# Token features of a second attention layer made channel-major, their norms taken by matmul, a longer ring for the softmax weights, and another order of work

### Which function is being tuned?

```python
def _L0_conv_ref(x, qkv_w, proj_w, proj_b):          # x: (16, 384, 32, 32), 12 heads of 32
    qkv = jnp.einsum('bnc,oc->bno', xt, qkv_w)
    attn = jax.nn.softmax(jnp.einsum('bhnd,bhmd->bhnm', q, k) * SCALE, axis=-1)
    out = jnp.einsum('bhnm,bhmd->bhnd', attn, v)
    out = jnp.einsum('bnc,oc->bno', out, proj_w) + proj_b

def _L1_conv_ref(x, Wf, bf, Wv, bv, Wp, bp, sim_alpha, sim_beta):   # 8 heads of 48, 4 quadrants, 16 centres
    v = jnp.einsum('bchw,dc->bdhw', x, Wv) + bv[None, :, None, None]
    f = jnp.einsum('bchw,dc->bdhw', x, Wf) + bf[None, :, None, None]
    centers = _adaptive_avg_pool(f, 4, 4)            # f, v split in heads and folded in quadrants
    vc = _adaptive_avg_pool(v, 4, 4)
    cen_n = cen / jnp.maximum(jnp.linalg.norm(cen, axis=-1, keepdims=True), EPS)
    tok_n = tok / jnp.maximum(jnp.linalg.norm(tok, axis=-1, keepdims=True), EPS)
    sim = jax.nn.sigmoid(sim_beta + sim_alpha * jnp.einsum('bmc,bnc->bmn', cen_n, tok_n))
    sim = sim * one_hot(argmax(sim over centres))
    agg = (jnp.einsum('bmn,bnc->bmc', sim, v2) + vc) / (sim.sum(-1, keepdims=True) + 1.0)
    out = jnp.einsum('bmn,bmc->bnc', sim, agg)
    out = jnp.einsum('bdhw,od->bohw', out, Wp) + bp[None, :, None, None]

x = x + _L0_conv_ref(_gn(x), ...)
x = x + _L1_conv_ref(_gn(x), ...)
```

### What was edited?

The features of a quadrant are made channel-major: `fa` holds channel chunks 0 and 1, `fb` chunk 2, each chunk 128 channels x 256 tokens. ScalarE writes each chunk twice from PSUM, with the bias added: once as it is (`ft`), once squared (`sqt`). The squared chunks go back through TensorE as the stationary operand against a 128x8 head mask (`nrm`), which gives the squared norms token-major; VectorE clips them. `num` multiplies `ft` with the block-diagonal centres `bdc` directly, so `G`, `gc`, the bias row of `f` and the bias row of `num` are gone. The centres are made channel-major in the same way (`cenT`, `cn`, `cb`). `prob` holds three steps and not two. `NUM_AT`, `VB_AT`, `VA_AT`, `PROJ_AT` and the places of the `qk` items are other steps than before.

```diff
--- before.py
+++ after.py
...
-VECTOR = ("max", "nm", "qk", "gs1", "gs2", "hs1", "hs2", "proj", "cen", "cenT", "gc", "num", "agg", "MT", "outa", "outb", "bw")
-SCALAR = ("den", "va", "vb", "v8", "vc", "f", "v", "G", "sT", "aT", "bT")
...
+VECTOR = ("max", "nm", "qk", "gs1", "gs2", "hs1", "hs2", "proj", "cn", "cb", "nrm", "num", "agg", "MT", "outa", "outb", "bw")
+SCALAR = ("den", "va", "vb", "v8", "vc", "cenT", "fa", "fb", "v", "sT", "aT", "bT")
...
-NUM_AT = (21, 27, 33, 39)
+NUM_AT = (20, 26, 32, 38)
 DEN_AT = (9, 17, 25, 33, 41, 1)
-VB_AT = (1, 2, 4, 6, 7, 8, 10, 12)
-VA_AT = (34, 36, 37, 38, 40, 42, 44, 46)
-PROJ_AT = (2, 4, 5, 6, 7, 8)
+VB_AT = (0, 1, 2, 3, 7, 9, 11, 13)
+VA_AT = (33, 39, 40, 43, 43, 45, 46, 46)
+PROJ_AT = (2, 3, 5, 6, 7, 8)
+QK_AT = {4: 3, 10: 0, 12: 1, 14: 2, 20: 3, 23: 0, 27: 1, 29: 2, 35: 3, 41: 0, 44: 1, 47: 2}
...
+    if S in QK_AT and (ahead1 if QK_AT[S] == 3 else ahead2):
+        out.append(("qk", QK_AT[S]))
...
-    fixed = {9: ("hs1 0",), 11: ("hs2 0",), 13: ("cen 0", "vc 0"), 14: ("f 0",), 15: ("f 1",), 16: ("v 0", "cenT 0"),
-             17: ("G 0",), 18: ("v 1", "gc 0", "G 1"), 20: ("G 2",)}
+    fixed = {9: ("hs1 0",), 11: ("hs2 0",), 13: ("cenT 0", "vc 0"), 15: ("cn 0",), 16: ("cb 0",)}
     out += [(x.split()[0], int(x.split()[1])) for x in fixed.get(S, ())]
     for q, n in enumerate(NUM_AT):
-        if q and S in (n - 5, n - 4):
-            out.append(("f", 2 * q + S - n + 5))
-        if q and S in (n - 1, n):
-            out.append(("v", 2 * q + S - n + 1))
-        out += [("num", q)] * (S == n) + [("agg", q), ("sT", q)] * (S == n + 4) + [("aT", q)] * (S == n + 5)
-        out += [("MT", q)] * (S == n + 6) + [("outa", q), ("outb", q)] * (S == n + 7)
+        out += [("fa", q)] * (S == n - 4) + [("fb", q)] * (S == n - 3) + [("nrm", q)] * (S == n - 2)
+        out += [("v", 2 * q)] * (S == n - (1 if q else 2)) + [("v", 2 * q + 1)] * (S == n - (0 if q else 1))
+        out += [("num", q)] * (S == n)
+        out += [("agg", q), ("sT", q)] * (S == n + 4) + [("aT", q)] * (S == n + 5)
+        out += [("MT", q)] * (S == n + 7) + [("outa", q), ("outb", q)] * (S == n + 8)
...
-        for k, n in ((2, 20), (0, 22), (1, 23)):
+        for k, n in ((2, 20), (0, 21), (1, 22)):
...
-            if q:
-                at[n - 5].append(("xn1", q))
+            at[n - 5].append(("xn1", q))
...
-        prob = sb("prob", [P, 4, N])
+        prob = sb("prob", [P, 6, N])
...
-                    elif kind in ("cen", "vc"):
+                    elif kind == "cenT":
                         pe.wait_ge(pxn_ready, win.count1(1, 1))
-                        w = wf if kind == "cen" else wv
+                        for d in range(KC):
+                            for k in range(KC):
+                                last = mm(out[:, 64 * d:64 * d + 64], wf[:, k, d * P:d * P + P], pxs[:, k, :],
+                                          start=(k == 0), stop=(k == KC - 1))
+                    elif kind == "cn":
+                        pe.wait_ge(freed_act, win.freed(win.number(("cenT", 0)))[1])
                         for k in range(KC):
-                            last = mm(out[0:64, 0:C], pxs[:, k, :], w[:, k, :], start=(k == 0), stop=(k == KC - 1))
-                    elif kind in ("f", "v"):
+                            last = mm(out[96:104, 0:64], mask_d[:, k, :], csqt[:, k, :], start=(k == 0), stop=(k == KC - 1))
+                    elif kind == "cb":
+                        pe.wait_ge(crn_ready, win.count1(1, 1))
+                        for k in range(KC):
+                            last = mm(out[:, 64 * k:64 * k + 64], mask_back[:, k, :], cn2[96:104, 1, :], start=True, stop=True)
+                    elif kind == "vc":
+                        for k in range(KC):
+                            last = mm(out[0:64, 0:C], pxs[:, k, :], wv[:, k, :], start=(k == 0), stop=(k == KC - 1))
+                    elif kind == "v":
                         q, hf = divmod(a, 2)
-                        pe.wait_ge(xn1_ready, win.count1(QUADS, q + 1))
-                        w = wf if kind == "f" else wv
                         for k in range(KC):
-                            last = mm(out[:, 0:C], xn1[:, k, hf * P:hf * P + P], w[:, k, :],
-                                      start=(k == 0), stop=(kind == "v" and k == KC - 1))
-                        if kind == "f":
-                            last = mm(out[:, 0:C], ks[96:99, 0, 0, 0:P], nmp[96:99, :, :].rearrange("p k n -> p (k n)"),
-                                      start=False, stop=True)
-                    elif kind == "cenT":
-                        pe.wait_ge(cen_ready, win.count1(1, 1))
-                        for k in range(KC):
-                            last = mm(out[:, 64 * k:64 * k + 64], cen[:, k * P:k * P + P], ident[0:64, 0:64],
-                                      start=True, stop=True)
-                    elif kind == "gc":
-                        pe.wait_ge(bd_ready, win.count1(1, 1))
-                        for k in range(KC):
-                            last = mm(out[96:97, :], bf_c[:, k:k + 1], bdc[:, k, :], start=(k == 0), stop=(k == KC - 1))
-                    elif kind == "G":
-                        pe.wait_ge(bd_ready, win.count1(1, 1))
-                        for k in range(KC):
-                            last = mm(out[:, :], wfn[:, k, a * P:a * P + P], bdc[:, k, :], start=(k == 0), stop=(k == KC - 1))
+                            last = mm(out[:, 0:C], xn1[:, k, hf * P:hf * P + P], wv[:, k, :], start=(k == 0), stop=(k == KC - 1))
+                    elif kind in ("fa", "fb"):
+                        if kind == "fa":
+                            pe.wait_ge(xn1_ready, win.count1(QUADS, a + 1))
+                        for e, d in enumerate((0, 1) if kind == "fa" else (2,)):
+                            for k in range(KC):
+                                last = mm(out[:, e * QT:e * QT + QT], wf[:, k, d * P:d * P + P], xn1[:, k, :],
+                                          start=(k == 0), stop=(k == KC - 1))
+                    elif kind == "nrm":
+                        pe.wait_ge(freed_act, win.freed(win.number(("fb", a)))[1])
+                        for hf in range(2):
+                            for k in range(KC):
+                                last = mm(out[:, HEADS1 * hf:HEADS1 * hf + HEADS1], sqt[:, k, hf * P:hf * P + P], mask_d[:, k, :],
+                                          start=(k == 0), stop=(k == KC - 1))
                     elif kind == "num":
                         if a == 0:
-                            pe.wait_ge(freed_act, win.freed(win.number(("G", 2)))[1])
-                            pe.wait_ge(freed_dve, win.freed(win.number(("gc", 0)))[1])
+                            pe.wait_ge(bd_ready, win.count1(1, 1))
                         for hf in range(2):
-                            o = out[:, hf * P:hf * P + P]
                             for k in range(KC):
-                                mm(o, xn1[:, k, hf * P:hf * P + P], gmat[:, k, a * P:a * P + P],
-                                   start=(k == 0), stop=False)
-                            last = mm(o, ones[96:97, :], gcr[:, a * P:a * P + P], start=False, stop=True)
+                                last = mm(out[:, hf * P:hf * P + P], ft[:, k, hf * P:hf * P + P], bdc[:, k, a * P:a * P + P],
+                                          start=(k == 0), stop=(k == KC - 1))
...
-                    elif kind == "f":
-                        if a > 1:
-                            act.wait_ge(sq_used, win.count1(8, a - 1))
-                        ins = nc.scalar.activation(sq[:, a % 2, :], out[:, 0:C], ACT.Square)
+                    elif kind == "cenT":
+                        for k in range(KC):
+                            c = out[:, 64 * k:64 * k + 64]
+                            nc.scalar.activation(cent[:, k, :], c, ACT.Identity, bias=bf_c[:, k:k + 1])
+                            ins = nc.scalar.activation(csqt[:, k, :], c, ACT.Square, bias=bf_c[:, k:k + 1])
+                    elif kind in ("fa", "fb"):
+                        if a and kind == "fa":
+                            act.wait_ge(work_ready, win.ready(win.number(("num", a - 1))))
+                        for e, k in enumerate((0, 1) if kind == "fa" else (2,)):
+                            c = out[:, e * QT:e * QT + QT]
+                            nc.scalar.activation(sqt[:, k, :], c, ACT.Square, bias=bf_c[:, k:k + 1])
+                            ins = nc.scalar.activation(ft[:, k, :], c, ACT.Identity, bias=bf_c[:, k:k + 1])
...
-                        ins = nc.scalar.activation(gmat[:, a, :], out[:, :], ACT.Copy)
...
-                            act.wait_ge(work_ready, win.ready(win.number(("num", a - 1))))
+                            act.wait_ge(work_ready, win.ready(win.number(("v", 2 * a - 1))))
...
-                    R = S - 2
+                    R = S - 3
                     act.wait_ge(score_ready, win.count(192, 4 * S + h + 1))
```

(99 more changed lines are left out.)

38 lines of the change are left out of this document (6 added, 32 removed).

### What did one profiled run look like?

The page is one execution under the profiler, slowest core; times in us unless marked ns, Lnnn a source line. Parts: engine busy times, 40 slices in busy tenths (PEclk is TensorE's granted clock), DMA queues, the critical chain, the costliest instruction groups (busy, mean ns, idle before and its releaser), DMA issues.

```text
span 5651.4 us, 82839 instructions
## 1 busy us (share of the span) xinstructions
PE 5215.6 (92%) x21593; PEld 2595.9 (46%) x21593; DVE 3483.5 (62%) x6014; ACT 2318.7 (41%) x4522; POOL 3495.7 (62%) x1572
## 2 busy tenths in 40 slices
PE   6899999999999999999999999999999999999987
PEld 3444544445444454544445444444444444445443
DVE  4765665656666566665666656566566665766643
ACT  1544444444443444434444344434444444444441
POOL 1876665666666566666666656666666665666671
PEclk8999999999999999999999999999999999999998
DMA  3211211212112111021110211112121211212100
GB/s 95 56 52 35 56 49 27 60 31 66 39 28 58 43 54 44 23 69 36 52 41 24 74 31 55 38 35 63 31 59 35 56 46 27 63 35 58 29 23 12
DMA packets 119004, 255.44 MB, mean 45 GB/s; under 512 B 35235, under 2 KB 40422, under 8 KB 118502
## 3 DMA queue, kind: packets, MB, share of 16 engines
q1 hardware_dynamic: 118502, 249.61, 16.3%
HBM read 71.74 MB, written 25.17 MB: 17 GB/s over the span
## 4 chain that ended last, share of the span: by engine, by line
PE 69%; DVE 16%; issue 8%; ACT 2%; SPq 1%; DMA 1%; POOL 1%; DVEq 1%; ACTq 0%; POOLq 0%
PE bank L480 9%; PE bank L617 9%; PE bank L674 9%; PE bank L473 9%; PE bank L689 9%; DVE mx L914 6%; PE bank L605 5%; PE bank L486 3%; PE bank L634 2%; PE bank L661 2%; PE bank L649 2%; DVE bdc L1089 1%; DVE rden L1111 1%; PE bank L642 1%; PE bank L665 1%
## 5 line engine op out<-in xcount | busy, mean ns | idle before, releaser
L1245 POOL TENSOR_TENSOR psums<-psums,prob 128x1024 f32<-128x1024 f32 x1152 | 2691.2, 2360 | 998.4 <-ACT prob L836 994.3
L914 DVE TENSOR_REDUCE mx<-bank 128x1 f32<-128x512 f32 x3072 | 2000.4, 677 | 917.4 <-PE bank L473 868.9
L836 ACT ACTIVATE prob<-bank 128x512 f32<-128x512 f32 x3072 | 1604.6, 602 | 873.8 <-PE bank L674 808.6
L473 PE MATMUL bank<-ks,qs 96*128 96x512 f32 x3072 | 1413.7, 462 | 106.8 <-DVE mx L914 89.0
L674 PE MATMUL bank<-qs,ks 98*128 98x512 f32 x3072 | 1287.1, 460 | 46.6 <-issue 22.8
L1245 POOL TENSOR_TENSOR psums<-prob 128x1024 f32<-128x1024 f32 x192 | 448.4, 2356 | 916.7 <-PE bank L583 830.2
L473 PEld LDWEIGHTS bank<-ks,qs 96*128 96x128 f32 x3072 | 595.2, 194 | 543.8 <-DVE mx L914 340.1
L689 PE MATMUL bank<-prob,vt 128*32 128x512 f32 x6144 | 841.3, 620 | 0.7 <-ACT prob L836 0.7
L674 PEld LDWEIGHTS bank<-qs,ks 98*128 98x128 f32 x3072 | 572.4, 194 | 423.0 <-ACT prob L836 224.7
L480 PE MATMUL bank<-xn,wqkv 128*128 128x512 f32 x1152 | 549.5, 614 | 77.0 <-DVE mx L914 73.0
L480 PEld LDWEIGHTS bank<-xn,wqkv 128*128 128x128 f32 x1152 | 207.0, 192 | 399.0 <-issue 212.0
(11 more groups left out here) (130 smaller groups left out, 4050.6 us busy)
## 6 DMA issues: line engine op xcount, KB each, us to landing
ks<-kst SPq DMA_DIRECT2D x576, 128.0 KB, 2.3
qs<-qst SPq DMA_DIRECT2D x1152, 64.0 KB, 2.0
xc<-x SPq DMA_DIRECT2D x75, 512.0 KB, 3.5
xr<-x SPq DMA_DIRECT2D x51, 512.0 KB, 4.5
y<-xr SPq DMA_DIRECT2D x48, 512.0 KB, 3.6
qs<-nmp SPq DMA_DIRECT2D x192, 8.0 KB, 1.8
wqkv<-qkv_t SPq DMA_DIRECT2D x1, 1728.0 KB
cst<-consts SPq DMA_DIRECT2D x1, 644.5 KB
```

Of the source, the lines that this page charges most:

```text
L473: return mm(out, qs[0:96, half_buf, h, qt * P:qt * P + P], ks[0:96, buf, h, kh * 512:kh * 512 + 512], start=True, stop=True)
L836: nc.scalar.activation(prob[:, (2 * S + h // 2) % 4, (h % 2) * 512:(h % 2) * 512 + 512], score[(4 * S + h) % 3][:, :], ACT.Exp, scale=SCAL ...
L914: return v.tensor_reduce(mx[:, half, i, m % 2:m % 2 + 1], out[:, :], AX.X, ALU.max)
L1245: nc.gpsimd.tensor_tensor(psums[:, p, :], so_far, prob[:, (2 * S + p) % 4, :], ALU.add).then_inc(sum_done, 1)
```

### What were the times without the change?

| | before |
|---|---|
| median of three runs, us | 5663.51 |
| the profiled execution's own time, us | 5653.21 |
| its span in the trace, us | 5651.4 |
| granted TensorE clock, share of full speed | 0.973 |
| busy TensorE (matmuls) | 5215.6 us, 92% |
| busy VectorE, GpSimd | 3483.5 us, 62%; 3495.7 us, 62% |
| busy ScalarE | 2318.7 us, 41% |
| chain that ended last | TensorE 69%, VectorE 16%, issue 8% |

### Faster or slower?

New time over old: 1.0109, so slower.

| | before | changed |
|---|---|---|
| median, us (4 runs each) | 5663.69 | 5718.14 |
| range, us | 5649.99 to 5665.74 | 5713.08 to 5739.85 |
| ratio, 95% interval | 1 | 1.0109 (1.0077 to 1.014) |
| the profiled execution's own time, us | 5653.21 | 5739.85 |
| its granted TensorE clock | 0.973 | 0.933 |

The profiled execution of the changed kernel is the longest of its four, some 20 us above their median.

The account below looks back on a forecast made before the run. TensorE, busy for 92% of the span, was taken to bound the kernel. Removing 299 us and 10 us and adding 113 nets about 196; with 53 us of idle gone, 5663.5 becomes about 5415 us, 5310 to 5530 eight times in ten.

Parts of the forecast that it names:

- the centre path as even: Centres' new channel-major path: its added and removed work was counted as cancelling, with no us in the sum.
- no engine but TensorE passes 62%: Profile before: TensorE is busy for 92% of the span and no other engine for more than 62%.
- the third step of weights: Ring of weights (`prob`): a third step lets ScalarE run ahead of GpSimd and evens out light steps; no us given.
- the four removed groups: TensorE: centres through Wf 134.5 us, similarities' bias row 61.9, features' bias row 58.7, centres' bias 43.8; together 298.9 us.
- the norms by matmul: TensorE: 384 added matmuls, 768 instructions with 8 columns, at most about 113 us.
- the features' wait for their tokens: TensorE idle, 53.1 us waiting for the same step's normalised tokens; counted as gone, since features come a step later.
- The features themselves: TensorE: 576 matmuls of 256 columns, 295 us against 304.8 before, 10 less.
- ScalarE's added passes: ScalarE gains six passes of 256 columns per quadrant, in front of exponentials; named as a cost without us.
- VectorE's shorter waits: VectorE loses the norm reductions, which can only shorten its waits; no us given.
- The way to a slower kernel that was named: ScalarE's passes hold ring banks: 192 stalls of 1.5 us cost 288 us, about 5700 us; chance of slower 0.04.

### Why was the prediction wrong?

The prediction took 196 us off TensorE's busy time and 53 us off its idle time and came to 5415 us; the changed kernel took 5718. Two costs, of 170 and 116 us, were not in the sum; with both taken out the kernel took 5432.

**The main cause is one GpSimd instruction that the change turned round.** The centres' squared norms used to lie as 64 partitions x 8 values and now lie as 8 partitions x 64. The power that makes inverse roots of them takes 10.53 us there and took 1.64, on the same 512 values. TensorE needs its result in the next step and stood still for it 104.1 us in all, and in the sample looked at the clock was at half around it. With a multiplication in the power's place, which leaves the centres un-normalised, the changed kernel took 5548 us, 170 less. In the profiled executions, which lie 194 us apart, TensorE's idle time fell by 99 us and its busy time by 95, with the granted clock at 0.958 in place of 0.933: waiting and slower matmuls cost about the same. By an estimate from these granted clocks, TensorE stood at half clock for about 770 us with the power and 470 without it. With the power kept and the matmuls that need it moved two steps later, the kernel took 5591. The same power put into the kernel before made that 214 us slower, 5878 against 5664.

**The step that failed is the one that counted the centre path as even.** For TensorE's matmuls on that path this was nearly right: 36.3 us and 14.0 us went, 35.9, 8.3 and 24.1 came, 18 us more. GpSimd's part had no term. That no engine but TensorE passes 62% was no reason to leave it out: the instruction stands in a chain from TensorE over ScalarE, VectorE and GpSimd back to TensorE within three steps of about 7 us, and a power's time goes by values per partition. The profile of before had the price: 553 ns for one value per partition, 1644 for 8, 2906 for 16. The last two give 158 ns for each, which makes 1644 + 56 x 158, about 10.5 us, for 64.

**The second step that failed is that the new places had no term, and so cost nothing.** The prediction took from the new order of work that the features come a step after their tokens, and left lighter steps to the third step of weights, which was to even them out. With the multiplication in the power's place and the values, the queries and keys and the projections of the first layer put back at their old steps, the kernel took 5432 us, 116 less than with the new ones. In the profiled executions, 106 us apart, 49 us of that are idle time of TensorE (455 to 406 us): 34 us less waiting for VectorE's part of queries and keys, its residual update and its aggregate, 21 us less for its row maxima, and some smaller waits that grew. The other 57 us are busy time. Which of the moved items does it was not separated, and the two costs were taken out in this order only.

**With both costs out the sum came out, in part by luck.** The forecast for busy and idle time starts from the 5215.6 us busy and 435.8 idle of the kernel before; the other rows are profiled executions, whose own times lie up to 22 us from the medians.

| TensorE, us | busy | idle | median time |
|---|---|---|---|
| forecast | 5020 | 383 | 5415 |
| changed kernel | 5184 | 554 | 5718 |
| with a multiplication for the power | 5088 | 455 | 5548 |
| and the first layer's work at its old steps | 5031 | 406 | 5432 |

The last two kernels leave the centres un-normalised; the fastest one measured that does the whole computation is the one with the power kept and its matmuls two steps later, 5591 us.

The terms that had a price held: the four removed groups, 298.9 us, were gone, the norms by matmul, put at 113 us at most, cost 98.3, and the features' wait for their tokens, 53.1 us, became 2.7. The features themselves, forecast at 295 us, took 333 in the changed kernel and 303 with the multiplication, so most of that miss went with the power. That the idle time came so near is luck: the prediction named ScalarE's added passes and VectorE's shorter waits without a price for either, and the two nearly cancel. TensorE's wait for the exponentials, first in the kernel before, then in the last kernel of the table, grew by 58 us:

```profile
PE bank L674 <- ACT prob L836: 22.8, 22, 2.4
...
PE bank L656 <- ACT prob L821: 80.4, 93, 2.6
```

Its waits for VectorE's row maxima, summed over all lines, fell by 60 us, from 221 to 161.

**The way to a slower kernel that was named is not the one that was taken.** It was that ScalarE's new passes hold a bank of the ring and stall TensorE by 1.5 us at each group of features and norms, 288 us in all. In the changed kernel TensorE's idle time ahead of features and norms was 24.8 and 12.8 us. The passes did lengthen the wait for the exponentials, but that was not the missing time: with half of the added passes over the features left out (on top of the multiplication) it halved, 82.9 to 41.0 us, and the kernel took 5539 us against 5548. The third step of weights did what was said for ScalarE, whose wait for GpSimd's sums went from 55.2 to 0.2 us, but with two steps again the time rose by only 13 us, which is within the noise of the comparison.

### What carries over to other kernels?

When a change makes a tile channel-major that was token-major, price every instruction on it again by its values per partition, on engines that are not the bottleneck too, and ask which engine waits for it and in which step. Price the order of work as a part of its own: here the first layer's new places cost 116 us of the 249 that the sum had promised, and putting them back shows that in one run. A wait of TensorE costs more than its length where the clock falls with it: a power added to the kernel before made TensorE wait 141.5 us and cost 214.

### What did the runs show of the hardware?

A power on GpSimd costs about 158 ns for each value of a partition, on top of about 0.4 us (an estimate from these rows), with 8, 32, 64 or 128 partitions alike: 553 ns at 32x1, 1644 at 64x8, 2903 at 128x16, 10528 at 8x64. A multiplication at 8x64 takes 291 ns. The Trainium skill, GPSIMD Engine Reference, section Architecture, says that each of the engine's eight cores "owns partitions [16k, 16k+15] for ordinary compute"; the trace agrees that spreading over partitions is what pays, with 1644 ns at 64x8 for the same 512 values.

The granted clock fell to 0.50, 1.2 GHz, in a stretch in which TensorE was busy for 3.38 of 7 us, and stood there for the next 14 us, into which the wait for the power fell (busy 4.86 and 3.23 of 7 us). With that wait gone the same stretch, 3.36 of 7 us, was followed by 0.64 over 7 us and then 1.00. The Trainium skill, TensorE: Matmul & The Clock Gate, part 1, puts it as "the default state is throttled, and activity releases the throttle"; this case agrees, for one more power alone took the granted clock of the kernel before from 0.973 to 0.949.

Taking the squaring passes off ScalarE, with a constant tile in place of the squares, lowered TensorE's granted clock, from 0.958 to 0.949, and gave back in busy time 40 of the 49 us that it had saved in idle time. No run here shows why.
